# Rotary position encoding done feature-major: keys and queries projected already transposed, only keys turned back

**Trace summary.** How to read it: one execution, slowest core, us unless ns; L and a number is a source line. 1 busy time by engine, 2 the same in 40 slices (tenths; PEclk the granted TensorE clock), 3 DMA queues, 4 the chain that set the end, 5 groups by cost and what they waited for, 6 DMA issues and landing times.

```text
span 1841.7 us, 39338 instructions
## 1 busy us (share of the span) xinstructions
PE 1774.2 (96%) x13180; PEld 1583.4 (86%) x13180; DVE 1358.3 (74%) x3391; ACT 724.9 (39%) x1376; POOL 736.2 (40%) x678
## 2 busy tenths in 40 slices
PE   6799999999999999999999999999999999999988
PEld 3688889888889888888988888988888898888877
DVE  3777777777777777777777777777777777787752
ACT  0344333344433344433344443334443334444333
POOL 1444443444443444444344444344444434444310
PEclk9999999999999999999999999999999999999999
DMA  6000000000000000000000000000000000000032
GB/s 203 4 4 12 12 11 9 7 12 7 12 12 9 11 7 7 12 12 11 9 7 12 7 12 12 9 11 7 7 12 12 11 9 7 11 8 12 9 116 75
DMA packets 37460, 34.40 MB, mean 19 GB/s; under 512 B 10112, under 2 KB 33088, under 8 KB 36992
## 3 DMA queue, kind: packets, MB, share of 16 engines
q1 hardware_dynamic: 33344, 29.94, 5.4%
q0 software_dynamic: 4096, 4.20, 1.1%
HBM read 21.24 MB, written 12.88 MB: 19 GB/s over the span
## 4 chain that ended last, share of the span: by engine, by line
PE 76%; DVE 15%; ACT 4%; issue 2%; POOL 1%; DMA 1%; ACTq 0%; DVEq 0%; POOLq 0%
PE resid L858 14%; PE resid L824 7%; PE ring L788 6%; PE ring L846 5%; PE ring L800 5%; PE ring L778 5%; PE ring L735 5%; PE ring L767 4%; PE ring L736 4%; PE ring L804 3%; PE ring L848 3%; ACT x L599 3%; PE ring L835 3%; DVE x_split L1032 3%; DVE rot_c L1076 3%
## 5 line engine op out<-in xcount | busy, mean ns | idle before, releaser
L483 POOL TENSOR_TENSOR kq<-rot_c,rot_s 128x512 f32<-128x512 f32 x384 | 487.9, 1274 | 499.9 <-DVE rot_s L1078 499.9
L1076 DVE TENSOR_TENSOR rot_c<-ring,cos_t 128x512 f32<-128x512 f32 x384 | 263.7, 687 | 59.0 <-PE ring L736 57.4
L858 PE MATMUL resid<-fc,hid 128*128 128x192 f32 x1536 | 278.0, 330 | 0.0
L573 ACT ACTIVATE kq_t<-ring 128x512 f32<-128x512 f32 x384 | 203.1, 605 | 160.3 <-PE ring L767 160.3
L1078 DVE TENSOR_TENSOR rot_s<-ring,sin_t 128x512 f32<-128x512 f32 x384 | 260.7, 679 | 0.0
L858 PEld LDWEIGHTS resid<-fc,hid 128*128 128x128 f32 x1536 | 248.8, 190 | 8.1 <-issue 5.3
L613 ACT ACTIVATE hid<-ring,fc_b 128x512 f32<-128x512 f32 x192 | 132.0, 688 | 244.0 <-PE ring L848 244.0
L767 PE MATMUL ring<-ident,kq 128*128 128x128 f32 x1536 | 187.3, 276 | 2.3 <-POOL kq L483 2.3
L788 PE MATMUL ring<-kq_t 128*128 128x128 f32 x1536 | 189.2, 276 | 0.2 <-DVE state L1099 0.2
L788 PEld LDWEIGHTS ring<-kq_t 128*128 128x128 f32 x1536 | 184.1, 192 | 6.0 <-issue 0.4
L767 PEld LDWEIGHTS ring<-ident,kq 128*128 128x128 f32 x1536 | 175.4, 145 | 7.1 <-POOL kq L483 2.9
(11 more groups left out here) (133 smaller groups left out, 3011.4 us busy)
## 6 DMA issues: line engine op xcount, KB each, us to landing
out<-res SPq DMA_DIRECT2D x32, 192.0 KB, 2.0
sin_t<-in_sin_t SPq DMA_DIRECT2D x1, 3072.0 KB, 18.4
out<-res SPq DMA_DIRECT2D x32, 96.0 KB
sin_t<-in_ain_t SPq DMA_DIRECT2D x8, 384.0 KB, 6.0
out<-res SPq DMA_DIRECT2D x32, 91.5 KB
emb<-in_table,ids POOLq DMA_INDIRECT x128, 2.4
kq<-in_aout_t SPq DMA_DIRECT2D x3, 576.0 KB, 5.8
cos_t<-in_cos_t SPq DMA_DIRECT2D x1, 1536.0 KB, 11.7
```

Source lines behind the costliest of these rows:

```text
L483: nc.gpsimd.tensor_tensor(kq[:, p, t, :, :].rearrange("p g d -> p (g d)"), rot_c[:, n % 3, :], rot_s[:, n % 3, :], ALU.add).then_inc(s_rot, 1)
L573: nc.scalar.activation(kq_t[:, p % 2, j, :], bank_of("kq_t_ready", 4 * p + j)[:, :], ACT.Copy)\
L858: last = mm(hb[t // 2][:, (t % 2) * D:(t % 2 + 1) * D], hid[:, m, t * P:(t + 1) * P], fc2[:, m, :], start=False, stop=m == NF - 1, skip_gr ...
L1076: V.tensor_tensor(rot_c[:, n % 3, :].rearrange("p (g s d) -> p g s d", g=4, s=2), src, cos_t[:, t, p, :, :].unsqueeze(2).broadcast_to([P, ...
```

**Old kernel.**

| | before |
|---|---|
| time, median of 3 runs | 1843.77 us (1840.49 to 1845.45) |
| span of the profiled execution | 1841.7 us |
| PE (TensorE matmul) busy | 1774.2 us, 96% |
| PEld (weight load) busy | 1583.4 us, 86% |
| DVE (VectorE) busy | 1358.3 us, 74% |
| ACT (ScalarE) busy | 724.9 us, 39% |
| POOL (GpSimd) busy | 736.2 us, 40% |
| granted TensorE clock, mean | 0.994 of full speed |

**Computes.**

```python
h = low_rank_embedding(x)                                   # (32, 512, 192), float32
n = layernorm(h)
Q, K, V = n @ Wq, n @ Wk, n @ Wv                            # 6 heads, 128 wide (V: 64)
Q, K = xpos(Q, +1), xpos(K, -1)
# xpos: [x1*cos - x2*sin, x1*sin + x2*cos], x1 and x2 the halves of a head's 128 features
out = (Q @ K.T * 128**-0.5 * decay_mask) @ V                # per head, causal
h = h + (groupnorm(out) * silu(n @ Wg)) @ Wo
h = h + ffn(layernorm(h))                                   # class rows: routed layer
```

**Patch.** Keys and queries are projected with the weights as the stationary operand, one 128-feature block of one head (`e`) at a time, so the result already has features on partitions and tokens along the free axis. The halves that rotary swaps now lie on different partitions: ScalarE copies them crosswise from PSUM (`swap_halves`, two copies of 64 partitions), VectorE makes only the cosine product, GpSimd the sine product and the sum. Queries are used as they come; only the keys of the first three chunks are turned back (`turn_keys`, 6 transposes per pair) and evacuated (`k_rows_evac`) for the states. The cosine and sine tables are loaded in more pieces and turned at setup by 72 transposes and 36 ScalarE copies. Within a body `outputs(i, 0)` now comes ahead of `turn_x2`, key-value products come later, and VectorE masks the first scores ahead of `split_x2`.

```diff
+    jobs = [value(2), value(3), rotary(1, 0)] + k_rows[0] + [rotary(1, 1)] + scores[0] + [states[0], gate(0)]
+    jobs += [rotary(1, 2), outs[0]] + [("x2_t_ready", c, 3, BACK) for c in range(3)]
+    jobs += [rotary(1, 3), hidden(0), rotary(2, 0), hidden(1), gate(1), gn(0)] + k_rows[1] + [hidden(2), states[1]]
...
+            for p in range(NP):
+                load(cos_f[:, p, 0:2, :].rearrange("q e (t f) -> q (e t) f", t=2), a["cos_t"][:, :, p, :, :].rearrange(
+                    "q t g d -> q t (g d)"), s_tables[p])
+                for t in range(NT):
+                    load(sin_f[:, p, :, t * P:(t + 1) * P], a["sin_t"][:, t, p, :, :], s_tables[p])
...
-            def rotate(i, p, t):
-
-                n = NT * p + t
-                pool.wait_ge(s_rotm, NT * NP * i + n + 1)
-                if t == 0 and later(i):
-                    pool.wait_ge(s_kv, NP * (i - 1) + p + 1)
-                nc.gpsimd.tensor_tensor(kq[:, p, t, :, :].rearrange("p g d -> p (g d)"), rot_c[:, n % 3, :],
-                                        rot_s[:, n % 3, :], ALU.add).then_inc(s_rot, 1)
+            def rotate(i, p, e):
+
+                n = NE * p + e
+                pool.wait_ge(s_swap, NE * NP * i + n + 1)
+                nc.gpsimd.tensor_tensor(rot_s[:, n % 3, :], rot_s[:, n % 3, :], sin_f[:, p, e, :], ALU.mult)\
+                    .then_inc(s_sin, 1)
+                if e == 0 and later(i):
+                    pool.wait_ge(s_o, NP * (i - 1) + p + 1)
+                pool.wait_ge(s_rotm, NE * NP * i + n + 1)
+                pool.wait_ge(s_sin, NE * NP * i + n + 1)
+                nc.gpsimd.tensor_tensor(kq_t[:, p, e, :], rot_c[:, n % 3, :], rot_s[:, n % 3, :], ALU.add).then_inc(s_rot, 1)
...
+            def table_evac(q):
+                p, k = q // FILLS, q % FILLS
+                src = bank[q % RING]
+                if k < NE // 2:
+                    act.wait_ge(s_tabT, FILLS * p + NE // 2)
+                    for e in (0, 1):
+                        for half in (0, 1):
+                            last = nc.scalar.activation(cos_f[half * HALF:(half + 1) * HALF, p, 2 * k + e, :],
+                                                        src[e * HALF:(e + 1) * HALF, :], ACT.Copy)
+                else:
+                    act.wait_ge(s_tabT, q + 1)
+                    last = nc.scalar.activation(sin_f[:, p, k - NE // 2, :], src[:, :], ACT.Copy)
+                last.then_inc(s_tab, 1)
+
+            def swap_halves(i, p, e):
+
+                n = NE * p + e
+                act.wait_ge(s_proj, NE * NP * i + n + 1)
+                if n >= 3 or later(i):
+                    act.wait_ge(s_rot, NE * NP * i + n - 2)
+                src = bank_of("rotary_products", n)
+                nc.scalar.activation(rot_s[0:HALF, n % 3, :], src[HALF:DK, :], ACT.Copy)
+                nc.scalar.activation(rot_s[HALF:DK, n % 3, :], src[0:HALF, :], ACT.Copy).then_inc(s_swap, 1)
+
+            def k_rows_evac(i, p):
 
                 if p == 2:
-                    act.wait_ge(s_o, NP * i + 1)
+                    act.wait_ge(s_kv, NP * i + 1)
                 elif later(i):
-                    act.wait_ge(s_o, NP * i - (0 if p == 0 else 1))
-                for j in parts:
-                    act.wait_ge(s_T, 12 * i + 4 * p + j + 1)
-                    nc.scalar.activation(kq_t[:, p % 2, j, :], bank_of("kq_t_ready", 4 * p + j)[:, :], ACT.Copy)\
-                        .then_inc(s_t, 1)
+                    act.wait_ge(s_kv, NP * i - (0 if p == 0 else 1))
+                for j in range(2):
+                    act.wait_ge(s_kT, 2 * NP * i + 2 * p + j + 1)
+                    nc.scalar.activation(k_rows[:, p % 2, j, :, :].rearrange("p c d -> p (c d)"),
+                                         bank_of("k_rows_ready", 2 * p + j)[:, 0:(NT - 1) * DK], ACT.Copy).then_inc(s_krow, 1)
...
+                swap_halves(i, 1, 0)
                 if has_back:
                     h2_class_rows(b)
-                pair_evac(i, 0, range(3))
+                k_rows_evac(i, 0)
+                swap_halves(i, 1, 1)
                 if has_back:
                     x2_norm(b)
-                pair_evac(i, 0, (3,))
                 gate_tanh(i, 0)
+                swap_halves(i, 1, 2)
+                att_evac(i, 0)
                 if has_back:
                     x2_evac(b)
-                att_evac(i, 0)
+                swap_halves(i, 1, 3)
                 if has_back:
                     gelu(b, 0)
+                swap_halves(i, 2, 0)
+                if has_back:
                     gelu(b, 1)
                 gate_tanh(i, 1)
-                pair_evac(i, 1)
+                k_rows_evac(i, 1)
                 if has_back:
                     gelu(b, 2)
+                swap_halves(i, 2, 1)
...
                     norm_evac(i + 1)
-                pair_evac(i, 2)
+                    swap_halves(i + 1, 0, 0)
+                k_rows_evac(i, 2)
+                if has_next:
+                    swap_halves(i + 1, 0, 1)
                 gn_apply(i, 1)
+                if has_next:
+                    swap_halves(i + 1, 0, 2)
+                    swap_halves(i + 1, 0, 3)
                 att_evac(i, 2)
...
+            def turn_tables(p):
+                pe.wait_ge(s_tables[p], N_TABLES)
+                stage = cos_f[:, p, 0:2, :].rearrange("q e (t f) -> q (e t) f", t=2)
+                for k in range(FILLS):
+                    q = FILLS * p + k
+                    if q >= RING:
+                        pe.wait_ge(s_tab, q - RING + 1)
+                    for t in range(NT):
+                        at = slice(t * P, (t + 1) * P)
+                        source = stage[:, t, k * P:(k + 1) * P] if k < NE // 2 else sin_f[:, p, k - NE // 2, at]
+                        last = nc.tensor.transpose(bank[q % RING][:, at], source, ident[:, :])
+                    last.then_inc(s_tabT, 1)
+
+                at = slice(p * PC + e * DK, p * PC + (e + 1) * DK)
+                o = take(pe, i - turn, "rotary_products", NE * p + e)
+                mm(o[:, :], w_hi[:, at], norm_t[:, :], start=True, stop=False)
+                mm(o[:, :], w_lo[:, at], norm_t[:, :], start=False, stop=True).then_inc(s_proj, 1)
...
-            def turn_pair(i, p):
-
-                pe.wait_ge(s_rot, NT * NP * i + NT * (p + 1))
-                for j in range(4):
-                    o = take(pe, i, "kq_t_ready", 4 * p + j)
-                    for t in range(NT):
-                        last = nc.tensor.transpose(o[:, t * P:(t + 1) * P], kq[:, p, t, 2 * (j % 2) + j // 2, :], ident[:, :])
-                    last.then_inc(s_T, 1)
+            def turn_keys(i, p):
+
+                pe.wait_ge(s_rot, NE * NP * i + NE * p + 2)
+                for j in range(2):
+                    o = take(pe, i, "k_rows_ready", 2 * p + j)
+                    for c in range(NT - 1):
+                        at = slice(c * P, (c + 1) * P)
+                        last = nc.tensor.transpose(o[:, at], kq_t[:, p, j, at], ident[:, :])
+                    last.then_inc(s_kT, 1)
 
             def key_values(i, p):
 
+                pe.wait_ge(s_krow, 2 * NP * i + 2 * p + 2)
                 if p == 0:
                     pe.wait_ge(s_v, NT * (i + 1))
                 o = take(pe, i, "state_steps", 3 * p + 2)
                 for c in range(NT - 1):
                     for j in range(2):
                         h = 2 * p + j
-                        last = mm(o[:, c * P + j * DV:c * P + (j + 1) * DV], kq[:, p, c, j, :],
+                        last = mm(o[:, c * P + j * DV:c * P + (j + 1) * DV], k_rows[:, p % 2, j, c, :],
                                   v[:, c, h * DV:(h + 1) * DV], start=True, stop=True)
                 last.then_inc(s_kv, 1)
 
             def scores(i, p, j):
 
-                pe.wait_ge(s_t, 12 * i + 4 * p + 2 * j + 2)
+                pe.wait_ge(s_rot, NE * NP * i + NE * p + 3 + j)
                 o = take(pe, i, "probs_ready", 2 * p + j)
                 for c in range(NT):
                     at = slice(c * P, (c + 1) * P)
-                    last = mm(o[:, at], kq_t[:, p % 2, 2 * j, at], kq_t[:, p % 2, 2 * j + 1, at], start=True, stop=True)
+                    last = mm(o[:, at], kq_t[:, p, j, at], kq_t[:, p, 2 + j, at], start=True, stop=True)
                 last.then_inc(s_score, 1)
...
                 project_v(i, 3)
                 project(i, 1, 0)
-                turn_pair(i, 0)
+                turn_keys(i, 0)
                 project(i, 1, 1)
-                key_values(i, 0)
                 scores(i, 0, 0)
                 scores(i, 0, 1)
+                key_values(i, 0)
                 project_gate(i, 0)
-                if has_back:
-                    turn_x2(b)
                 project(i, 1, 2)
                 outputs(i, 0)
+                if has_back:
+                    turn_x2(b)
                 project(i, 1, 3)
                 if has_back:
                     hidden(b, 0)
...
```

(145 more changed lines are left out.)

8 lines of the change are left out of this document (2 added, 6 removed).

**After the run.** The kernel now needs 30.2% more time.

The changed kernel takes 2398.4 us (median of 4 runs, 2390.96 to 2404.24) against 1843.51 us before (median of 4 runs): a ratio of 1.302, 95% interval 1.299 to 1.304. The profiled execution spans 2395.3 us, 553.6 us more than that of before.

The account below looks back on a forecast made before the run. TensorE, busy 96% of the span, was taken to bound the kernel. Net 3.7 - 2.5 = 1.2 us a body saves 37 us over 31 bodies, setup adds 24: 1844 - 37 + 24 = 1831 us, range 1785 to 1868.

Parts of the forecast that it names:

- thirty of 48 transposes leave: TensorE, each sequence: 30 of 48 transposes removed at 0.122 us each, saving 3.7 us a body, 117 us in all.
- TensorE waits about 3 us at the body's head: Before the first attention outputs: layernorm starts 1 to 1.5 us later, so TensorE waits about 3 us instead of 0.8.
- some 0.3 us of waits elsewhere: Rest of the body: TensorE waits some 0.3 us besides the wait at the body's head.
- VectorE sheds half of its rotary products: VectorE in the body: half of the rotary products go, so it bounds nothing.
- GpSimd's two passes, 31 us a body, fit: GpSimd: from one pass of 1.27 us to two per job, about 31 us, fitting a body of 54 us.
- setup adds 24 us: First projection waits for 72 transposes and 36 copies, about 20 us of ScalarE, and a longer rotary chain: 24 us.
- The strongest way to the other side: Layernorm another 1.5 us later, keys delayed by GpSimd: 1.2 us or more a body, 1868 us; slower given 0.30.

**Why the prediction was wrong.**

**What was measured, and its main cause.** The change made the kernel 30% slower, 2398 us against 1844. The main cause is VectorE's queue, which is worked off in order: what TensorE needs next stands late in it, behind the second layernorm's `split_x2` or behind rotary products that wait for TensorE's projection and now for ScalarE's swap as well. TensorE idled 14.5 us in a loop body (one sequence) of 71.7 us; before, 0.8 of 54.4. With four entries of that queue moved forward, and nothing else changed, the kernel took 1997 us: 401 of the 555 us. The change itself had moved two of the four back, `split_embeddings` and `normalise_embeddings`. That the moves would have helped any kernel as much is ruled out by the 0.8 us: over 31 bodies TensorE idled only some 24 us before. Which of the four moves brings how much is open, but for one: the split embeddings alone gave 117 us.

**Second cause: GpSimd's second pass.** With most of the sine product taken out of GpSimd as well, the time fell by another 181 us, to 1816 us; taken out alone, it gave 242 us (and the four moves, made after it, 340 us). VectorE's instructions on SBUF data took several times their time when they met a GpSimd pass (`emb_norm` went from 426 to 1518 ns on average). The two causes meet in the same waits: directly ahead of the wait of 2.1 us for the normalised embeddings, held instructions (`emb_norm` 1.52 us, the cast behind it 1.24) took 2.0 us more than they do alone. How much of the 181 us is that hold, and how much is GpSimd delivering late, no run parts; with the four moves made, none of TensorE's waits between 600 and 1400 us ended at GpSimd, which speaks for the hold.

**Amplifier: TensorE's clock.** Behind three of the waits (3.8, 4.4 and 2.1 us) TensorE worked at half clock (0.50 in the windows behind them). Filling the waits with useless transposes brought the mean clock from 0.879 to 0.988 and the time to 2204 us, 195 us less. This overlaps with the two causes, since fewer waits cost less clock: the three savings are not to be added.

**Step by step.**
- Forecast: thirty of 48 transposes leave, 3.7 us a body, and TensorE's time counts. Right in size: at full clock the changed kernel's own TensorE work is about 50 us a body, against 53.6 before.
- Forecast: TensorE waits about 3 us at the body's head, because the first attention outputs need states that come after the layernorm's split. Right: 3.8 us measured, with 2.5 us of split and 0.9 us of states ahead of it. The split was held not by the late layernorm alone (it ended at 1068.81 us), but as much by VectorE's own queue, where the masking of scores ended at 1068.98 us.
- Forecast: some 0.3 us of waits elsewhere. This is the step that failed. The other waits came to 10.7 us a body: 4.4 for the split embeddings, 2.3 and 0.8 for the group norm's variances, 2.1 for the normalised embeddings, 0.8 for the last pair's states, 0.35 for ScalarE. Over 31 bodies the 10.4 us too little are 322 of the 567 us by which the forecast of 1831 us was off. Its reckoning follows only the body's head through the queues; the change had put `split_embeddings` behind `rotary(i, 2, 1)`, whose projection TensorE issues just ahead of the transposes that need the split.
- Forecast: VectorE sheds half of its rotary products, so it bounds nothing. Its rotary work did halve (two products of 0.69 and 0.68 us became one of 0.69). But all waits but one ended at VectorE, at 57% busy. An engine that works in order bounds by when it gets to an entry, not by its share.
- Forecast: GpSimd's two passes, 31 us a body, fit. They did (31.5 us, and GpSimd was busy 39.8 us in all, of 71.7), and the second pass cost 181 to 242 us all the same, as far as the waits show by holding VectorE.
- The clock was no term of the sum. It was about 7 us a body, 200 to 220 us in all, the other large part of what was missed.
- Forecast: setup adds 24 us. The first projection came 18.1 us later; a longer rotary chain of the first sequence, the rest of that term, was not seen apart.
- The strongest way to the other side was named as a late layernorm and late keys, 1868 us: the right direction, with neither the queue behind the rotary product nor the clock in it.

**What to carry to other kernels.**

When a step gets one more engine in its path, follow every entry that stands behind it in the in-order queues: each now waits for that longer path too, and it matters where TensorE waits for such an entry. Move independent work ahead of such entries, all of it at once, since a wait mended alone was partly handed on to the next. GpSimd time isn't free for being idle time: look at which VectorE instructions on SBUF data will run beside it, and look at what a stall costs in clock as well as in time.

**What the runs showed of the hardware.**

- VectorE instructions of 128x1 elements, 159 ns alone, took 0.9 to 1.2 us when they met a GpSimd pass (`gn_d` 0.94 us, `gn_c` 1.19 us at 1048.27 us), and `gn_c` 503 ns on average in the changed kernel: for their length, such tiny instructions suffer most. Products with an input in PSUM kept their 690 ns.
- It goes both ways: a GpSimd pass that began 0.04 us after a VectorE instruction on SBUF data took 1.51 us instead of 1.28.
- Swapping halves across partitions costs ScalarE two copies of 594 and 589 ns for 64 partitions each, 1.2 us, where one copy of 128 partitions takes 598 to 605 ns: half the partitions barely make it faster.
- With 82 useless transposes more in each body, the kernel became 195 us faster: the body was granted the full clock, and its own TensorE work took 50.4 us instead of 57.2. Not every wait cost clock: behind one of 2.1 us it was 0.50, behind one of 2.3 us it was 1.00.
